# Local-attention layers: each head of a pair on its own half of the TensorE rows and its own PSUM bank

## The edit

- A score matmul takes one head: 64 rows of `QT` and `KT`, 32 query columns, 64 keys. It goes to the row half and to the PSUM bank of its head (`own(e)`, `head(e, hp)`), so a tile has 64 score matmuls of 64 columns where it had 32 of 128. The same holds for the values. `KT` and `win` hold no zeros, and their `memset`s are gone.
- Scores (`s`) and values (`a`) are one piece each per tile. The four pieces `s0 s1 a0 a1` are gone, and the one-column matmul ahead of each piece of values with them. The mask, one matmul of 128 rows and 512 columns per piece, becomes 8 matmuls of 64 rows and 32 columns, each streaming 512 columns.
- Keys leave PSUM in two ScalarE copies of 128 partitions instead of four of 64. `QT` and `KT` have two buffers; `o` and `OT` have memory of their own, where they shared `prob` and `probT`.
- VectorE and ScalarE take the halves of softmax by head of the pair (`e`), no longer by group of pairs; the step lists of all three engines are reordered.

```diff
     NOT_TURNS = "VKQas"
-    EVEN = "p0 K p1 Y V F a0 k0 Q q0 q1 a1 k1 o0 s0 o1 s1 B w".split()
-    ODD = "G0 K p0 V p1 a0 G1 U0 q0 k0 Q G2 q1 a1 k1 o0 s0 U1 o1 s1 U2 w".split()
+    EVEN = "p0 K p1 Y V F a k0 Q q0 k1 q1 o0 s o1 B w".split()
+    ODD = "G0 p0 K p1 V G1 U0 a k0 Q q0 G2 k1 q1 o0 s U1 o1 U2 w".split()
...
-        KT = sb("KT", [P, PAIRS, 2, WIN + P])
...
-        QT = sb("QT", [P, PAIRS, P])
-        win = sb("win", [P, 2, P // WIN, PAIRS, 2, DH])
+        QT = sb("QT", [P, 2, PAIRS, P])
+        win = sb("win", [P, 2, P // WIN, PAIRS, DH])
         prob = sb("prob", [P, PAIRS, 2, 2 * WIN])
         probT = sb("probT", [P, PAIRS, P])
         mx = sb("mx", [P, H])
         rs = sb("rs", [P, H])
         rr = sb("rr", [P, H])
-        o = prob[:, :, :, :]
-        OT = probT
+        o = sb("o", [P, PAIRS, 2, DH])
+        OT = sb("OT", [P, PAIRS, P])
...
                 for e in range(2):
                     h = 64 * e
-                    sp.dma_start(win[h:h + 32, u, 0, :, e, :], by_head(v[P - WIN:P, 1 - u, e, :])).then_inc(win_in[u], 16)
-                    sp.dma_start(win[h + 32:h + 64, u, 0, :, e, :], by_head(v[0:WIN, u, e, :])).then_inc(win_in[u], 16)
+                    sp.dma_start(win[h:h + 32, u, 0, :, :], by_head(v[P - WIN:P, 1 - u, e, :])).then_inc(win_in[u], 16)
+                    sp.dma_start(win[h + 32:h + 64, u, 0, :, :], by_head(v[0:WIN, u, e, :])).then_inc(win_in[u], 16)
                     for w in range(1, P // WIN):
-                        sp.dma_start(win[h:h + 64, u, w, :, e, :], by_head(v[WIN * (w - 1):WIN * (w + 1), u, e, :]))\
+                        sp.dma_start(win[h:h + 64, u, w, :, :], by_head(v[WIN * (w - 1):WIN * (w + 1), u, e, :]))\
                             .then_inc(win_in[u], 16)
             for layer in range(2):
...
                 transposes(take(a, f"{what}{g}"), lambda j: hat[:, u, x, (4 * g + j) * P:(4 * g + j + 1) * P])
-            def scores(a, g):
-
+            def scores(a):
+
+                t, u = (a + 1) % NT, (a + 1) % 2
                 for what in "kq":
-                    pe.wait_ge(tr_act, turns.number((a, f"{what}{g}"), "act"))
+                    pe.wait_ge(tr_act, turns.number((a, f"{what}1"), "act"))
                 if a >= 0:
-                    pe.wait_ge(norm_done, part(a, g))
-                t = (a + 1) % NT
-                nc.tensor.matmul(psD[:, g * BANK:(g + 1) * BANK].rearrange("p (h j) -> p h j", j=2 * WIN), m.identb[:, :],
-                                 m.band[:, t:t + 1, :].broadcast_to([P, PAIRS, 2 * WIN]), start=True, stop=True)
-                for hp in range(4 * g, 4 * g + 4):
+                    pe.wait_ge(norm_done, part(a, 1))
+                for w in range(P // WIN):
+                    for e in range(2):
+                        rows = own(e)
+                        first = int(t == 0 and w == 0)
+                        nc.tensor.matmul(psD[WIN * w:WIN * (w + 1), bank(e)].rearrange("p (h j) -> p h j", j=2 * WIN),
+                                         m.identb[rows, 64 * e:64 * e + WIN],
+                                         m.band[rows, first:first + 1, :].broadcast_to([64, PAIRS, 2 * WIN]),
+                                         start=True, stop=True)
+                for hp in range(PAIRS):
                     for w in range(P // WIN):
-                        last = nc.tensor.matmul(psD[WIN * w:WIN * (w + 1), hp * P:(hp + 1) * P].rearrange("p (e j) -> p e j", e=2),
-                                                QT[:, hp, WIN * w:WIN * (w + 1)], KT[:, hp, :, WIN * w:WIN * (w + 2)],
-                                                start=False, stop=True, skip_group_check=True)
+                        for e in range(2):
+                            last = nc.tensor.matmul(psD[WIN * w:WIN * (w + 1), head(e, hp)],
+                                                    QT[own(e), u, hp, WIN * w:WIN * (w + 1)],
+                                                    KT[own(e), u, hp, WIN * w:WIN * (w + 2)],
+                                                    start=False, stop=True, skip_group_check=True)
                 last.then_inc(s_ps, 1)
-            def values(a, g):
+            def values(a):
                 u = a % 2
-                pe.wait_ge(tr_act, turns.number((a, f"p{g}"), "act"))
-                if g == 0:
-                    pe.wait_ge(win_in[u], START + (a - u) * 80 + 160)
-                pe.wait_ge(sub_done, part(a, g))
-
-                nc.tensor.matmul(psD[:, g * BANK:g * BANK + 1], m.identb[:, :], m.identb[:, 0:1], start=True, stop=True)
-                for hp in range(4 * g, 4 * g + 4):
+                pe.wait_ge(tr_act, turns.number((a, "p1"), "act"))
+                pe.wait_ge(win_in[u], START + (a - u) * 80 + 160)
+                pe.wait_ge(sub_done, part(a, 1))
+                for hp in range(PAIRS):
                     for w in range(P // WIN):
-                        last = nc.tensor.matmul(psD[WIN * w:WIN * (w + 1), hp * P:(hp + 1) * P],
-                                                probT[:, hp, WIN * w:WIN * (w + 1)],
-                                                win[:, u, w, hp, :, :].rearrange("p e f -> p (e f)"),
-                                                start=True, stop=True)
+                        for e in range(2):
+                            last = nc.tensor.matmul(psD[WIN * w:WIN * (w + 1), head(e, hp)],
+                                                    probT[own(e), hp, WIN * w:WIN * (w + 1)], win[own(e), u, w, hp, :],
+                                                    start=True, stop=True)
                 last.then_inc(o_ps, 1)
             def heads(a, g):
-                pe.wait_ge(norm_done, part(a, g))
+                pe.wait_ge(norm_done, part(a, 1))
                 transposes(take(a, f"o{g}"), lambda j: o[:, 4 * g + j, :, :].rearrange("p e f -> p (e f)"))
             def project_out(a):
...
                     elif kind in "kq":
                         hats(a, kind, g)
                     elif kind == "a":
-                        values(a, g)
+                        values(a)
                     elif kind == "s":
-                        scores(a, g)
+                        scores(a)
                     elif kind in "GU":
                         gate_up(a, g, int(kind == "G"))
...
                     .then_inc(tr_act, 1)
-            def exponential(a, g):
-                act.wait_ge(sub_done, part(a, g))
-                nc.scalar.activation(prob[:, half(g), :, :], prob[:, half(g), :, :], ACT.Exp, scale=QK_SCALE).then_inc(exp_done, 1)
-
-            def keys_out(a, g):
-
-                act.wait_ge(halo_done, tile(a + 1))
-                if a < 0:
-                    act.wait_ge(zeroed, START + 4)
-                act.wait_ge(tr_ps, turns.number((a, f"k{g}"), "all"))
-                for e in range(2):
-                    h = slice(64 * e, 64 * e + 64)
-                    last = nc.scalar.activation(KT[h, 4 * g:4 * g + 4, e, WIN:WIN + P],
-                                                psum(a, f"k{g}")[h, :].rearrange("p (h t) -> p h t", t=P), ACT.Copy)
-                last.then_inc(tr_act, 1)
+            def exponential(a, e):
+                act.wait_ge(sub_done, part(a, e))
+                nc.scalar.activation(prob[:, :, e, :], prob[:, :, e, :], ACT.Exp, scale=QK_SCALE).then_inc(exp_done, 1)
             def halo(a):
-                scale = 0.0 if (a + 1) % NT == 0 else 1.0
-                act.wait_ge(s_ps, part(a, 1))
-                nc.scalar.activation(KT[:, :, :, 0:WIN], KT[:, :, :, P:P + WIN], ACT.Copy, scale=scale).then_inc(halo_done, 1)
+                act.wait_ge(tr_act, turns.number((a - 1, "k1"), "act"))
+                if a >= 1:
+                    act.wait_ge(s_ps, tile(a))
+                if (a + 1) % NT == 0:
+                    nc.scalar.activation(KT[:, (a + 1) % 2, :, 0:WIN], KT[:, a % 2, :, P:P + WIN], ACT.Copy, scale=0.0)
+                else:
+                    nc.scalar.activation(KT[:, (a + 1) % 2, :, 0:WIN], KT[:, a % 2, :, P:P + WIN], ACT.Copy)
             def guess_inverse_norms(a):
...
             def copied(a, name):
-                g = int(name[1])
-                if name[0] == "k":
-                    keys_out(a, g)
-                else:
-                    out(a, name, (QT if name[0] == "q" else probT)[:, half(g), :])
+                g, u = int(name[1]), (a + 1) % 2
+                if name[0] in "kq" and a >= 1:
+                    act.wait_ge(s_ps, tile(a))
+                if name == "k0" and a < 0:
+                    act.wait_ge(zeroed, START + 2)
+                out(a, name, {"k": KT[:, u, half(g), WIN:WIN + P], "q": QT[:, u, half(g), :], "p": probT[:, half(g), :],
+                              "o": OT[:, half(g), :]}[name[0]])
             def slot(a):
                 layer, place = divmod(a, NT)
...
-            ODD = "G0 p0 K p1 halo G1 V q0 k0 Q G2 q1 k1 o0 input tables o1 e0 guess e1".split()
```

(85 more changed lines are left out.)

## The program it belongs to

```python
# for each of DEPTH = 6 layers, HEADS = 16, DIM_HEAD = 64, WINDOW = 32
q, k, v = split(shift_tokens(x) @ Wqkv)                # per head, 64 wide
q, k = rotary(l2norm(q) * qs), rotary(l2norm(k) * ksc)
# queries of a window of 32 see the keys of their own window and of the one before: 64 keys
sim = einsum('bhwie,bhwje->bhwij', bq, bk2) * 8.0
sim = where(mask, -finfo.max, sim)                     # it < jb | it > jb + 32 | no window before
out = einsum('bhwij,bhwje->bhwie', softmax(sim), bv2)
x = out @ Wo + x
x = ffn(shift_tokens(x)) + x
```

## Baseline

| | before |
|---|---|
| time, median of 3 runs | 1592.08 us (1587.21 to 1727.99) |
| the profiled execution's own time (span), slowest core | 1586.5 us (cores: 1578.5 to 1586.5) |
| TensorE matmul busy | 1427.8 us, 90% |
| TensorE weight load busy | 1017.7 us, 64% |
| VectorE busy | 1165.2 us, 73% |
| ScalarE busy | 1107.4 us, 70% |
| GpSimd busy | 741.1 us, 47% |
| DMA packets, of these under 512 B | 214701, 206736 |

### Profiler output for the unedited kernel

One profiled execution on the slowest core, in us unless ns is written; L12 is line 12 of the kernel. 1 busy time (PEld: TensorE's weight loads), 2 busy tenths in 40 slices (PEclk: granted clock), 3 DMA queues, 4 the chain that ended last, 5 costly groups with the idle time before them and its releaser, 6 DMA issues. The chain is left out here.

```text
span 1586.5 us, 33675 instructions; the slowest of 8 cores (1578.5 to 1586.5 us)
## 1 busy us (share of the span) xinstructions
PE 1427.8 (90%) x12884; PEld 1017.7 (64%) x12884; DVE 1165.2 (73%) x1977; ACT 1107.4 (70%) x2096; POOL 741.1 (47%) x524
## 2 busy tenths in 40 slices
PE   4999999998689899989989998999899984899997
PEld 2455555554577677677767776777677763666666
DVE  3455555554898989999999889898999964555545
ACT  3677787874467777777777777777777773566654
POOL 3244434344555555555555555555555530434423
PEclk9899999999899999999999999999999997688888
DMA  4000000001532322232323222322222213000000
GB/s 126 1 6 7 7 8 8 2 3 37 122 73 55 76 73 68 69 94 58 78 69 98 63 69 69 94 68 55 68 58 65 63 34 121 23 1 1 1 1 4
DMA packets 214701, 79.04 MB, mean 50 GB/s; under 512 B 206736, under 2 KB 211088, under 8 KB 213392
## 3 DMA queue, kind: packets, MB, share of 16 engines
q1 hardware_dynamic: 214544, 76.90, 19.9%
HBM read 26.40 MB, written 0.13 MB: 17 GB/s over the span
## 5 line engine op out<-in xcount | busy, mean ns | idle before, releaser
L1311 POOL TENSOR_TENSOR b_t<-b_t 128x1024 f32<-128x1024 f32 x96 | 231.4, 2411 | 171.6 <-DVE b_t L1160 169.9
L538 POOL TENSOR_TENSOR a_prob<-a_prob,a_scale 128x1024 f32<-128x1024 f32 (+2 forms) x96 | 139.2, 1468 | 219.6 <-DVE a_scale L610 117.7
L1319 POOL TENSOR_TENSOR b_hat<-b_t,b_rn 128x1024 f32<-128x1024 f32 x96 | 180.9, 1906 | 96.9 <-DVE b_rn L1195 93.6
L582 DVE TENSOR_REDUCE a_nmax<-a_psS 128x2 f32<-128x1024 f32 (+2 forms) x96 | 92.0, 958 | 104.3 <-PE a_psS L394 78.7
L869 PE MATMUL b_psC<-ident,b_prob 128*128 128x128 f32 x768 | 118.0, 276 | 52.8 <-DVE xbT L1215 35.8
L1013 ACT ACTIVATE b_KT<-b_psC 64x512 f32<-64x512 f32 x192 | 113.7, 592 | 44.3 <-PE b_psC L869 43.2
L869 PEld LDWEIGHTS b_psC<-ident,b_prob 128*128 128x128 f32 x768 | 87.2, 141 | 83.9 <-ACT b_prob L1003 53.2
L869 PE MATMUL b_psC<-ident,b_hat 128*128 128x128 f32 x768 | 114.0, 282 | 21.3 <-ACT b_hid L1076 8.5
L485 ACT ACTIVATE a_prob<-a_psS,a_nmax 128x512 f32<-128x512 f32 (+2 forms) x192 | 109.7, 579 | 27.1 <-DVE a_nmax L582 16.0
L998 ACT ACTIVATE b_probT<-b_psC 128x512 f32<-128x512 f32 x192 | 114.0, 594 | 8.4 <-PE b_psC L869 6.6
L869 PEld LDWEIGHTS b_psC<-ident,b_hat 128*128 128x128 f32 x768 | 85.4, 142 | 53.5 <-issue 40.4
(11 more groups left out here) (256 smaller groups left out, 3728.2 us busy)
## 6 DMA issues: line engine op xcount, KB each, us to landing
b_win<-b_v SPq DMA_DIRECT2D x288, 128.0 KB, 3.0
b_win<-b_v SPq DMA_DIRECT2D x192, 64.0 KB, 2.4
b_w_raw<-in_b_wqkv SPq DMA_DIRECT2D x5, 1536.0 KB, 7.4
b_wo<-in_b_wo SPq DMA_DIRECT2D x6, 512.0 KB, 4.0
l_w_gu<-in_e_gate_up SPq DMA_DIRECT2D x1, 2304.0 KB, 15.9
b_w<-in_b_w SPq DMA_DIRECT2D x6, 341.0 KB, 3.5
b_w_raw<-in_b_wqkv SPq DMA_DIRECT2D x3, 512.0 KB, 7.4
l_w<-in_c_wqkv SPq DMA_DIRECT2D x1, 1536.0 KB, 7.8
```

What stands on the lines that cost most here:

```text
L538: nc.gpsimd.tensor_tensor(x, x, spread(scale[:, i % 2, c, :], 2, n), ALU.mult).then_inc(norm_done, 1)
L582: v.tensor_reduce(nmax[:, i % 2, c, :], psS[:, chunk(p, i, c) % 2, :, 0:width(i, c)], AX.X, ALU.max, negate=True)\
L1311: nc.gpsimd.tensor_tensor(t1[:, x, :], t1[:, x, :], t2[:, x, :], ALU.add).then_inc(add_done, 1)
L1319: nc.gpsimd.tensor_tensor(hat[:, u, 1 - x, :].rearrange("p (hp e f) -> p e hp f", e=2, f=DH), t1[:, x, :].rearrange("p (e hp f) -> p e hp ...
```

## Timing with the edit

The kernel now needs 8.6% more time.

The change makes the kernel slower: 1729.09 us, median of 4 runs (1726.36 to 1793.04), against 1591.59 us (1587.21 to 1727.99), a ratio of 1.0857, 95% interval 1.0829 to 1.0885. The forecast was 1525 us. In some executions of all these kernels one die (cores 0 to 3, or 4 to 7) ran at a lower clock; ratios leave these out, medians of runs don't, so runs are compared by ratio, by the span of the profiled execution's slowest core, or by the median span of its cores 0 to 3.

A forecast was written before the change was run, and what follows sets the result against it. TensorE, closely followed by VectorE, was taken to bound the kernel. A gain held to about 1.4 us a tile over 48 tiles is 67 us: 1592 - 67 = 1525 us, range 1475 to 1585.

The forecast's parts named there:

- TensorE bounds the stretch, VectorE closely behind it: In the steady stretch at full clock, TensorE is busy 182 and VectorE 178 of 200 us, ScalarE 153.
- Scores and values stream in half the time, up to 1.6 us saved per tile: TensorE's scores and values: 64 columns and row halves working together halve 4 x 0.8 us, saving up to 1.6 us.
- Each piece also costs 0.32 us ahead and 0.20 us behind; two pieces fewer save 1.0 us: TensorE around each piece: 0.32 us before and 0.20 us behind with nothing waited for; two pieces instead of four save 1.0 us.
- All together 1.5 to 2.5 us of TensorE per tile: TensorE's total saving per tile from streaming, fewer pieces and one-column matmuls, partly eaten by twice as many records: 1.5 to 2.5 us.
- Records are not limited by issue: TensorE's records start 26 ns apart, not limited by issue: they start in fours, 8 to 12 in flight within 30 ns.
- The strongest way to the other side is records 26 ns apart, 1640 to 1688 us: Row halves not streaming together, 256 records a tile: 3.3 us more, 1688 us, likelier 1640; slower by over 2% given 0.09.
- The new order lets VectorE work where it waited for values: VectorE's list: key rotations go ahead of the weighting, which waited 13.8 us of 200 for values.
- Lost overlap of the two pieces holds the gain to 1.4 us a tile: Softmax no longer overlaps in two pieces; with VectorE's only about 2 us per tile to give, gain is about 1.4 us.

## Review

### Why the prediction was wrong

The forecast was 1525 us and the kernel took 1729 us. The main cause is the order of the work that came with the single pieces, not the row halves. With full-row matmuls put back in place of the row halves and everything else of the change kept, no burst of small matmuls stopped, and the kernel was still 1.0501 times the old one. The full change is at 1.0857. Doubling the small matmuls in the old order, four bursts of 64 records per tile, gave a ratio of 1.0047 (0.9986 to 1.0108), no measurable amount. (A record is one instruction of the profile; each of these matmuls shows as two. A burst is a run of them with nothing between.)

The parts, by the median span of cores 0 to 3 of one execution of each kernel:

| kernel | us |
|---|---|
| before | 1584.8 |
| full change | 1714.8 |
| with VectorE's two gating steps put back | 1676.8 |
| with full-row matmuls | 1668.2 |
| with both | 1625.8 |

The 130 us between the first two divide so:

- **Some 47 us (1714.8 - 1668.2): bursts too long for the instruction supply.** The row halves make 128 records of what were 64, and the single piece puts them all in one burst. TensorE then stops in the middle of a burst, 22 times in 56 bursts, for 2 us on average and 3 at most, 43 of 620 us. It waits for nothing that the profile names, and each of the 22 stops ended 2.3 to 3.1 us after a 16 KB packet of instructions had started. With full-row records the stops are gone. With row halves in two pieces, records unchanged, they fall to 3 or 16 of 620 us. The figure is net: full-row bursts stream longer (1.95 us against 1.48), so it is not the price of the stops alone. Nor did fewer stops by themselves make a fast kernel: row halves in two pieces with 3 us of stops took 1665.3 us, 11.5 less than the single pieces beside the same VectorE list, as TensorE's wait for the residual (`xbT`) rose from 12.8 to 35.9 us of 620.
- **Some 38 us (1714.8 - 1676.8): two steps of VectorE's list.** The gating steps U1 and U2 had stood ahead of and between the two halves of the softmax and were moved behind both. TensorE waited up to 2.9 us in an odd slot for the bank that U1 empties, 25.7 of 620 us in all.
- **Some 41 us left with both undone (1625.8 - 1584.8).** The first transposes of a slot need both exponentials. In odd slots the change also moved the key projection behind the first of them; ScalarE's square of the keys and then VectorE's key rotation come after it. With both undone the rotation waited 55.4 us of 620 for the square, where it never did before, and VectorE's wait for the feed-forward matmuls behind `b_hid` was 22.0 us where it had been 4.6. A swap that took away TensorE's wait for the copy of the queries gained nothing (ratio 1.0425). Putting the key projection first seemed to give 20 us, by one core of each kernel at equal clock. How the rest divides is open.

The two edits together bring 89 us, 4 more than one by one. The clock made the first two parts dearer. In the 620 us it was 0.93 on average where it had been 1.00, and 0.50 for 6.8 us after one pause; each of the two edits alone brought it to 0.96 or 0.97, and both together to 1.00. A matmul of the output projection, which the change doesn't touch, took 277 ns before, 332 ns with the full change and 280 ns with both edits.

Step by step:

- *TensorE bounds the stretch, VectorE closely behind it.* Right as a reading of busy time, and misleading as a guide: with two engines at 9 tenths, what mattered was how exactly their lists fitted together. TensorE's idle time rose from 56 to 134 us of 620.
- *Scores and values stream in half the time, up to 1.6 us saved per tile.* The side was right, the size wrong. A burst of 128 row-half records that ran through took 1.48 us, so they start (1.48 - 0.225) / 127 = 9.9 ns apart, where half the old streaming, 53 ns for a set of 8, would be 6.7 ns. From first to last start a tile's scores and values took 4 x 0.80 = 3.2 us before and 2 x 1.26 = 2.5 us after: 0.7 us saved.
- *Each piece also costs 0.32 us ahead and 0.20 us behind; two pieces fewer save 1.0 us.* A wrong reading. The two idle times are of the weight loads. The matmul rows, whose ends are modelled, show no idle time at that place, with the mask ahead of the piece, so no run shows the 1.0 us:

```profile
L888 PE MATMUL b_psD<-b_KT,b_QT 128*32 128x128 f32 x640 | 21.6, 276 | 0.0
...
807.05 0.38 PE L884 MATMUL b_psD<-band,identb 128*128 128x512 bf16 x1
807.36 1.08 PE L888 MATMUL b_psD<-b_KT,b_QT 128*32 128x128 f32 x32
```

- *All together 1.5 to 2.5 us of TensorE per tile.* The groups concerned (scores, values, mask and the one-column matmuls) did fall, from 261.1 to 176.7 us busy in the whole run, 1.8 us a tile. TensorE as a whole gained nothing by it, 1427.8 against 1429.3 us busy, since the other matmuls became longer at the lower clock.
- *Records are not limited by issue.* Wrong in the step that counted, and put at nothing in the sum. The groups of four starting within 30 ns showed a quick sequencer over a short time; they say nothing of 256 instructions, weight loads and matmuls together, within 1.5 us. There 43 of 620 us were lost in stops.
- *The strongest way to the other side is records 26 ns apart, 1640 to 1688 us.* The side was right, the mechanism wrong: they started 9.9 ns apart, and the loss came from whole stops and from the lists.
- *The new order lets VectorE work where it waited for values.* That wait did fall, from 13.8 to 2.4 us of 200. But 14.3 us of waiting for the key squares and 7.6 us for the scores came in its place. The forecast looked at the one wait that the order removes and not at those it makes.
- *Lost overlap of the two pieces holds the gain to 1.4 us a tile.* It was named and priced as a discount on a gain. The runs show 41 / 48 = 0.9 us a tile of loss left with both edits in, in which this overlap and the place of the key projection are not told apart. That U1 and U2 sit behind both softmax halves could be read in the diff.

### What to carry to other kernels

When two engines are both at nine tenths, as here, take the merging of two pieces of a pipeline for a loss until shown otherwise: go through every list and ask, for each step that moved, which bank or buffer its successor on another engine needs. Count instructions per burst, not only columns: 128 pairs of weight load and matmul in 1.5 us stopped for instructions in 22 of 56 bursts, while bursts of 64 hardly did (3 of 620 us, and 16 where two of them stood 0.5 us apart). And price a pause on TensorE with the half clock behind it.

### What the runs showed of the hardware

- TensorE's instructions come in packets of 16 KB, one per 256 instructions (154 packets and 2.52 MB after, 105 and 1.72 MB before), and a burst can stop for up to 3.0 us until one is there: all 22 stops ended 2.3 to 3.1 us after a packet's start. The Trainium skill, page "Runtime: NRT & Kernel Launch", section "Instruction fetch mechanics", says that instructions are refilled in 16 KiB blocks of 256 and that crossing a block is mostly hidden. Packet size and count agree with this trace. Hidden it was in the kernel before and in full-row bursts of 64 records, but not in bursts of 128: 30.8 and 12.3 us of stops in 620.
- Small matmul records, each with its own weight load, started 26 ns apart with 128 rows and 128 columns, 15.0 ns apart with 128 rows and 64 columns (64 records in 1.17 us), and 9.9 ns apart with 64 rows and 64 columns. The Trainium skill, page "TensorE: Matmul & The Clock Gate", Part 3, "Measured speedup vs the span model", gives about 4 ns from tile to tile, beside packings of 512-column matmuls; for the small ones here the measured 9.9 ns decides.
- The kernel's DMA packets went from 214701 to 42719 when the target of the value windows became contiguous. No wait for them stood in the list of TensorE's waits before or after, so no gain from it is seen.
